# Queries and keys projected channels-first, split into bf16 parts once and stacked by DMA through DRAM

**Profile.** How to read it: one execution, slowest core, us unless ns; L and a number is a source line. 1 busy time by engine, 2 the same in 40 slices (tenths; PEclk the granted TensorE clock), 3 DMA queues, 4 the chain that set the end, 5 groups by cost and what they waited for, 6 DMA issues and landing times. The chain is left out here.

```text
span 227.5 us, 4213 instructions
## 1 busy us (share of the span) xinstructions
PE 193.7 (85%) x1532; PEld 120.5 (53%) x1532; DVE 174.3 (77%) x334; ACT 122.2 (54%) x201; POOL 115.9 (51%) x197
## 2 busy tenths in 40 slices
PE   8398397777396878979899888999999999999992
PEld 3145185444393656657676745565554457554460
DVE  0897999999999687997957977846666684666762
ACT  2047557554476796986868977713333330333330
POOL 8117775555766267666664484524333342433341
PEclk9979979999978899999999999999999999999998
DMA  4892000000000000000000000000000002000002
GB/s 157 292 399 95 1 0 3 1 0 4 0 3 0 0 0 3 4 0 3 0 3 3 1 0 3 1 1 3 0 0 0 3 0 92 0 0 3 0 1 92
DMA packets 4200, 6.67 MB, mean 29 GB/s; under 512 B 1081, under 2 KB 3641, under 8 KB 4052
## 3 DMA queue, kind: packets, MB, share of 16 engines
q1 hardware_dynamic: 3748, 5.98, 7.1%
q10 hardware_dynamic: 432, 0.43, 0.6%
HBM read 5.36 MB, written 1.05 MB: 28 GB/s over the span
## 5 line engine op out<-in xcount | busy, mean ns | idle before, releaser
L382 POOL TENSOR_TENSOR work<-work 128x512 f16<-128x512 f32 (+1 forms) x26 | 30.1, 1158 | 53.5 <-ACT work L526 53.5
L535 ACT ACTIVATE work<-ps 128x512 f32<-128x512 f32 (+1 forms) x26 | 15.5, 595 | 48.2 <-PE ps L1033 48.2
L1033 PE MATMUL ps<-xh,w 128*128 128x512 f16 (+1 forms) x104 | 39.5, 380 | 0.0
L1033 PE MATMUL ps<-xl,w 128*128 128x512 f16 (+1 forms) x104 | 39.4, 379 | 0.0
L626 DVE TENSOR_REDUCE top<-ps 128x2 f32<-128x512 f32 (+1 forms) x48 | 31.6, 686 | 8.6 <-PE ps L906 8.3
L816 DVE SCALAR_TENSOR_TENSOR work<-work,ps 128x512 f32<-128x512 f32 (+1 forms) x26 | 17.8, 686 | 20.3 <-ACT work L535 20.3
L478 ACT ACTIVATE work<-ps 128x768 f32<-128x768 f32 x32 | 25.9, 812 | 10.5 <-PE ps L973 10.2
L350 POOL TENSOR_SCALAR_AFFINE_SELECT work<-work 128x512 f32<-128x512 f32 x32 | 19.7, 640 | 17.5 <-ACT work L478 17.5
L1071 PE MATMUL ps<-w,work 128*128 128x256 bf16 (+1 forms) x208 | 27.0, 273 | 0.4 <-POOL work L382 0.4
L849 PE MATMUL ps<-w_qkvg,work 128*128 128x512 f32 (+1 forms) x64 | 25.9, 539 | 0.9 <-ACT work L414 0.9
L1071 PEld LDWEIGHTS ps<-w,work 128*128 128x128 f16 (+1 forms) x208 | 18.4, 97 | 7.8 <-issue 4.8
(11 more groups left out here) (146 smaller groups left out, 353.9 us busy)
## 6 DMA issues: line engine op xcount, KB each, us to landing
w<-in_w SPq DMA_DIRECT2D x1, 1584.0 KB
out<-att SPq DMA_DIRECT2D x4, 256.0 KB, 2.3
w<-in_w SPq DMA_DIRECT2D x1, 832.0 KB
w_qkvg<-in_wqkvg SPq DMA_DIRECT2D x1, 776.0 KB, 8.3
xin<-in_x SPq DMA_DIRECT2D x1, 768.0 KB, 6.9
b_qkv<-in_bqkv ACTq DMA_DIRECT2D x1, 384.0 KB, 4.3
xin<-in_x SPq DMA_DIRECT2D x1, 256.0 KB, 5.2
w_o<-in_wo SPq DMA_DIRECT2D x1, 256.0 KB, 7.7
```

Source lines behind the costliest of these rows:

```text
L382: pool.tensor_tensor(hp[0:r, 1, v % 4, :], h32[0:r, v % 4, :], hp[0:r, 0, v % 4, :], ALU.subtract).then_inc(hl_done, 1)
L1033: mm = pe.matmul(ps[0:r, k0 + n, :], w_13[:, n, k, j * P:j * P + r], part[:, k, t0:t0 + HALF], start=(k == 0 and m == 0), stop=(k == KT2 - ...
```

**Starting point.**

| | before |
|---|---|
| median of three runs | 228.97 us (228.66 to 229.11) |
| span of the profiled execution | 227.5 us |
| TensorE matmul busy | 193.7 us (85%) |
| VectorE busy | 174.3 us (77%) |
| ScalarE busy | 122.2 us (54%) |
| GpSimd busy | 115.9 us (51%) |
| first exponential of the loop starts | 78.7 us |
| DMA moved | 6.67 MB in 4200 packets |

**Task.**

```python
xn = _layernorm(x)
q = (xn @ Wq + bq).reshape(B, S, H, D)      # B, S, H, D = 4, 256, 16, 16
k = (xn @ Wk + bk).reshape(B, S, H, D)
v = (xn @ Wv + bv).reshape(B, S, H, D)
q = _apply_rope(q, cos, sin)                # pairs of even and odd channels are rotated
k = _apply_rope(k, cos, sin)
scores = einsum('bshd,bthd->bhst', q, k) / sqrt(D)
scores = where(causal, -inf, scores)
out = einsum('bhst,bthd->bshd', softmax(scores), v).reshape(B, S, E) @ Wo + bo
# experts: 8 routed (the best 2 by sqrt(softplus(xn @ gate_w.T)) + gate_b) and 1 shared, each
# silu(xn @ w1.T) * (xn @ w3.T), weighted, then @ w2.T, with 176 inner channels
x = x + out + experts(xn)
```

**Modification.** The projections of q and k are turned round: the weights are the stationary side, so that channels come out on the partitions, with all even channels of all heads in one bank and all odd ones in another, for a whole batch (256 tokens) at a time. ScalarE first copies the weights into that order, and cosines and sines are transposed into tables with channels on the partitions. The rotation then needs no strided halves. Each part is split once, as 128 x 1024 elements for a batch, written to a DRAM scratch, and read back by twelve DMAs of 16 partitions each for a batch, which put it into the rows of q_st and k_st where it is needed. Slots, their copies, their transposes and the evictions of those are gone. The bottom rows of k_st are filled by DMA. The load of the expert weights stands in the DMA queue behind the stacks of batch 0. Norming moves wholly to GpSimd. The working buffers of the first stage lie under the probabilities p_t, so the first exponentials of batch 0 and 1 wait until the parts of batch 2 and 3 are written out.

```diff
+        scratch = nc.dram_tensor("scratch", (BATCH, PARTS, 2, 2 * P, SEQ), BF16)
...
-            sp.dma_start(w_13[:, :, :, :], w13).then_inc(experts_in, 16)
-            sp.dma_start(w_2[:, :, :], w2).then_inc(experts_in, 16)
-            sp.dma_start(pick[:, :], rows_of).then_inc(experts_in, 16)
+            sp.wait_ge(fill_set, 2)
+            sp.dma_start(k_st[PRODUCTS:STACK, :, :, :].rearrange("p b (g h) t -> p (b g) (h t)", h=GH),
+                         filler.unsqueeze(1).to_broadcast([HD, BATCH * GROUPS, 4 * SEQ])).then_inc(zeros_in, 16)
+            sp.wait_ge(zeros_in, 16)
+            for i in range(GH):
+                sp.dma_start(k_st[PRODUCTS + PARTS * i:PRODUCTS + PARTS * (i + 1), :, :, :]
+                             .rearrange("p b (g i) t -> p i (b g) t", i=GH)[:, i],
+                             minus.unsqueeze(1).to_broadcast([PARTS, BATCH * GROUPS, SEQ])).then_inc(picks_in, 16)
+
+            def parts_away(b, n):
+                sp.wait_ge(part_done[n], b + 1)
+                sp.dma_start(scratch[b, n].rearrange("m (e p) t -> p (m e) t", e=2),
+                             parts[b % 2][n].rearrange("p m e t -> p (m e) t")).then_inc(parts_out[n], 16)
+
+            def slots_of(b, n):
+
+                sp.wait_ge(parts_out[n], 16 * (b + 1))
+                for m, (dst, name) in enumerate(((q_st, "q"), (k_st, "k"))):
+                    for s in range(TOPS):
+                        if SLOT_PARTS[name][s] == n:
+                            sp.dma_start(dst[s * HD:(s + 1) * HD, b, :, :].rearrange("p h t -> p (h t)"),
+                                         scratch[b, n, m].rearrange("(d h) t -> d (h t)", h=HEADS)).then_inc(stack_in[b], 16)
+
+            for b in range(BATCH):
+                parts_away(b, 0)
+                parts_away(b, 1)
+                slots_of(b, 0)
+                if b == 0:
+                    sp.dma_start(b_o[:, :], bo.partition_broadcast(P)).then_inc(late_in, 16)
+                    sp.dma_start(b_g[:, :], gate_b.partition_broadcast(P)).then_inc(late_in, 16)
+                    sp.dma_start(tie_s[:, :], tie.partition_broadcast(P)).then_inc(late_in, 16)
+                    sp.dma_start(w_o[:, :, :], wo.rearrange("(k p) n -> p k n", p=P)).then_inc(late_in, 16)
+                parts_away(b, 2)
+                slots_of(b, 1)
+                slots_of(b, 2)
+                if b == 0:
+                    sp.dma_start(w_13[:, :, :, :], w13).then_inc(experts_in, 16)
+                    sp.dma_start(w_2[:, :, :], w2).then_inc(experts_in, 16)
+                    sp.wait_ge(picks_in, 16 * GH)
+                    sp.dma_start(pick[:, :], rows_of).then_inc(experts_in, 16)
             for n in range(TILES // 2):
...
```

```diff
+            def rope(b):
...
+                c, s, to = with_cos[b % 2], with_sin[b % 2], turned[b % 2]
+                pool.tensor_tensor(to[:, :, 0, :], c[:, :, 0, :], s[:, :, 1, :], ALU.subtract).then_inc(roped, 1)
+                pool.tensor_tensor(to[:, :, 1, :], c[:, :, 1, :], s[:, :, 0, :], ALU.add).then_inc(roped, 1)
+
+            def part2(b):
+                pool.wait_ge(part_done[1], b + 1)
+                if b >= 2:
+                    pool.wait_ge(parts_out[2], 16 * (b - 1))
+                pool.tensor_tensor(parts[b % 2][2], rest_of[b % 2], parts[b % 2][1], ALU.subtract).then_inc(part_done[2], 1)
...
+            norm(0)
+            pool.wait_ge(ln_set, 2)
+            norm(1)
+            for b in range(BATCH):
+                if b + 2 < BATCH:
+                    norm(b + 2)
+                rope(b)
+                if b >= 2:
+                    part2(b - 2)
+            part2(BATCH - 2)
+            part2(BATCH - 1)
...
+            def part0(b):
+                act.wait_ge(roped, 2 * (b + 1))
+                if b >= 2:
+                    act.wait_ge(parts_out[0], 16 * (b - 1))
+                act.activation(parts[b % 2][0], turned[b % 2], ACT.Copy).then_inc(part_done[0], 1)
+
+            def part1(b):
+                act.wait_ge(rest_done, b + 1)
+                if b >= 2:
+                    act.wait_ge(parts_out[1], 16 * (b - 1))
+                    act.wait_ge(part_done[2], b - 1)
+                act.activation(parts[b % 2][1], rest_of[b % 2], ACT.Copy).then_inc(part_done[1], 1)
...
+            act.wait_ge(w_in, 16)
+            for e in range(2):
+                for m in range(2):
+                    act.activation(w_turned[:, :, m, e, :].rearrange("p k (f h) -> p k f h", f=FREQS),
+                                   w_qkvg[:, :, m * DIM:(m + 1) * DIM].rearrange("p k (h f e) -> p k e f h", f=FREQS, e=2)[:, :, e],
+                                   ACT.Copy).then_inc(w_turned_set, 1)
+            for b in range(BATCH):
+                if b + 1 < BATCH:
+                    x_parts(b + 1)
+                if b >= 1:
+                    part0(b - 1)
+                if b >= 2:
+                    part1(b - 2)
+            act.wait_ge(abs_done, 1)
+            act.activation(gt[:, 1], gt[:, 0], ACT.Exp, scale=-1.0).then_inc(e_done, 1)
+            part0(BATCH - 1)
+            part1(BATCH - 2)
+            act.wait_ge(u_done, 1)
+            act.activation(gt[:, 3], gt[:, 2], ACT.Ln).then_inc(ln_done, 1)
+
+            act.activation(spare[:, :], gt[:, 0, 0, 0:1], ACT.Exp, scale=-1.0)
+            part1(BATCH - 1)
+            top_turned(0)
 
...
+                elif pair == 0:
+                    for n in range(PARTS):
+                        act.wait_ge(parts_out[n], 16 * (b + 3))
...
```

```diff
+            def turn(b, e):
+
+                dve.wait_ge(odd_ready if e else even_ready, b + 1)
+                if b >= 2:
+                    dve.wait_ge(roped, 2 * (b - 1))
+                for m in range(2):
+                    raw = ps[:, 2 + 2 * (b % 2) + e, m * SEQ:(m + 1) * SEQ]
+                    bias = b_qk[:, 2 * m + e:2 * m + e + 1]
+                    dve.scalar_tensor_tensor(with_cos[b % 2][:, m, e, :], raw, bias, cos_t[:, :], ALU.add, ALU.mult)
+                    last = dve.scalar_tensor_tensor(with_sin[b % 2][:, m, e, :], raw, bias, sin_t[:, :], ALU.add, ALU.mult)
+                last.then_inc(odd_done if e else even_done, 1)
+
+            def values(b):
+                dve.wait_ge(vg_ready, b + 1)
+                dve.tensor_tensor(v_pad[:, 2 * b:2 * b + 2, :, 0:HD], ps[:, 6:8, 0:DIM].rearrange("p s (h d) -> p s h d", h=HEADS),
+                                  b_v.rearrange("p (h d) -> p h d", h=HEADS).unsqueeze(1).to_broadcast([P, 2, HEADS, HD]),
+                                  ALU.add).then_inc(v_done, 1)
+                dve.tensor_copy(z[:, 2 * b:2 * b + 2, :], ps[:, 6:8, DIM:DIM + EXPERTS]).then_inc(z_done, 1)
+
+            def rest(b):
+                dve.wait_ge(part_done[0], b + 1)
+                if b >= 2:
+                    dve.wait_ge(part_done[2], b - 1)
+                dve.tensor_tensor(rest_of[b % 2], turned[b % 2], parts[b % 2][0], ALU.subtract).then_inc(rest_done, 1)
...
+            for b in range(BATCH):
+                turn(b, 0)
+                turn(b, 1)
+                if b == 0:
+                    dve.wait_ge(bv_in, 16)
+                    dve.wait_ge(pads_set, 3)
+                values(b)
+                if b + 1 < BATCH:
+                    x_low(b + 1)
+                if b >= 1:
+                    rest(b - 1)
+            dve.wait_ge(z_done, BATCH)
+            dve.scalar_tensor_tensor(gt[:, 0], z[:, :, :], -1.0, z[:, :, :], ALU.mult, ALU.max).then_inc(abs_done, 1)
+            for n in range(4):
+                row_max(n)
+            rest(BATCH - 1)
+            dve.wait_ge(e_done, 1)
+            dve.tensor_scalar(gt[:, 2], gt[:, 1], 1.0, None, ALU.add).then_inc(u_done, 1)
+            for n in range(4, MAXES * AHEAD):
+                row_max(n)
...
+            def queries_keys(b):
+                pe.wait_ge(xt_done, b + 1)
+                if b == 0:
+                    pe.wait_ge(w_turned_set, 4)
+                for e, ready, used in ((0, even_ready, even_done), (1, odd_ready, odd_done)):
+                    if b >= 2:
+                        pe.wait_ge(used, b - 1)
+                    elif b == 1:
+                        pe.wait_ge(tables_set, 2)
+                    for m in range(2):
+                        for k in range(KT2):
+                            mm = pe.matmul(ps[:, 2 + 2 * (b % 2) + e, m * SEQ:(m + 1) * SEQ], w_turned[:, k, m, e, :],
+                                           xt[b % 2][:, k, :], start=(k == 0), stop=(k == KT2 - 1))
+                    mm.then_inc(ready, 1)
...
+            for b in range(BATCH):
+                queries_keys(b)
+                if b == 0:
+                    pe.wait_ge(wvg_in, 16)
+                if b + 1 < BATCH:
+                    x_turn(b + 1)
+                values_gate(b)
+            for n in range(MAXES * AHEAD):
+                max_scores(n)
+                if n == MAXES:
+                    pe.wait_ge(pads_set, 3)
```

(145 more changed lines are left out.)

230 lines of the change are left out of this document (46 added, 184 removed).

**After the run.** Slower: a run takes 2.0% more time than it did.

| | before | changed |
|---|---|---|
| median of four runs | 228.81 us (228.52 to 229.11) | 233.53 us (232.48 to 234.22) |
| ratio to before | 1 | 1.020 (95% interval 1.017 to 1.023) |
| span of the profiled execution | 227.5 us | 230.7 us (its own time 232.48 us) |
| TensorE matmul busy | 193.7 us | 181.0 us |
| VectorE busy | 174.3 us | 147.9 us |

The change made the kernel 2.0% slower, though every engine has less to do. The profiled execution is the shortest of its four, so its spans show 3.2 us of the 4.7 us between the medians. A ratio leaves out runs more than 1.5% above the fastest of the same kernel, which is four of the ten runs in one experiment.

A forecast was written before the change was run, and what follows sets the result against it. The prediction took the loop's start to be bound by q and k's road through DRAM, with GpSimd's work behind it: 80 us against 78.0, nothing given back later, so 228.97 + 2 = 231.0 us, range 221 to 241.

The forecast's parts named there:

- The side and the place: Whole kernel: slower, chance 0.55 (faster 0.40, same 0.05), decided in the stretch before the softmax loop by when its operands come.
- with nothing given back later: Softmax loop and experts: no further time lost or gained after the loop's start, so 228.97 + 2 = 231.0 us.
- The start: Entry of the softmax loop: TensorE near 76 us at best, taken as 80 us against 78.0 before.
- The range of 76 to 88 us for batch 2's stores: Before the loop: batch 1 and batch 2's stores, some 4 MB after the weights, end near 76 to 88 us.
- low-rate end: Road through DRAM before the loop: at half of 290 GB/s for narrow reads, the transfers end near 88 us.
- The rate of the reads that land on 16 partitions: Reading q and k parts back from DRAM: 290 GB/s with a few round trips, or half that rate.
- The projections: Before the loop: start near 15 us, about 7.5 us a batch on TensorE and VectorE, last batch projected near 46 us.
- The stacks of batch 0: Before the loop: batch 0's parts of q and k are back from DRAM near 50 us.
- The way to a faster kernel: Narrow reads at full rate, spread over the queue's idle time: loop starts near 72 us, kernel 223 us; faster 0.40.
- That second hold: DMA queue after batch 0's stacks: 2.5 MB of expert weights go through until about 59 us, before batch 1.

**Why the prediction was wrong.**

The main cause of the measured slowdown is the DMA queue. Between 38 and 97 us the DMA engines were busy 99% of the time for 11.3 MB (191 GB/s over 59 us), 2.5 MB of it expert weights and nearly all the rest parts of q and k on their way to DRAM and back; the projections and rotations were over at 42.5 us but could not reach the loop, which got its first exponential at 79.8 us where the old kernel had it at 78.7 us. Landing the same reads on 64 or 32 partitions instead of 16 took the kernel from 233.5 us (233.1 us when measured again) to 227.0 us, with scores of other numbers at the same cost; moving only the expert weights to the head of the queue gave a ratio to the old kernel of 0.988 where the changed kernel has 1.018 to 1.020; both together gave 220.7 us, 12.5 us less than the changed kernel beside it, with no other edit. Whether the gain of the first comes from the width of the landing or from the smaller packets that went with it, no run shows.

Point by point:

- **The side and the place were right.** The forecast was a slower kernel, with the front of the loop set by the road through DRAM and not by the engines. The first exponential waited 6.0 us for the stores of batch 2.
- **The step that failed was "with nothing given back later".** The loop's own loss was put at nothing, without a reason. The forecast was 231.0 us, 2 us above the old kernel, all of it from a later start of the loop; measured were 233.53 us, 4.7 us above. In the profile of the result the start of the exponentials cost 1.1 us and the loop lost another 2.1 us, 3.2 us in all; in a second profile of the changed kernel it was 1.4 and 3.0 us. The 2.1 us are 0.8 us while TensorE ran at half its clock after its long idle time, then 1.3 us at the ninth exponential. That one is the first of batch 1, whose room in the probabilities holds the parts of batch 3, and it waited for those stores. (Up to the fourteenth the lag fell again by 0.8 us, and at the fifteenth it was back.) ScalarE's timeline shows the wait:

```profile
95.63 0.81 ACT L510 ACTIVATE work<-ps 128x768 f32<-128x768 f32 x1 [1.22 <-DMA scratch<-work]
```

  In the second profile the ninth exponential fell back 1.1 us: ScalarE stood 1.0 us before it and began at 94.86 us, 0.1 us after the queue had seen the last store of batch 3 land. There the full clock was back at about 81 us and the first eight lost nothing, but it fell again in the loop, and after the ninth the lag grew by another 1.9 us, where the first profile ends with the lag that it had at the ninth. The windows from 104 to 110 us, of the result and then of the second profile, differ in the clock (1.00 and 0.72) after TensorE stood 1.9 us in both; that the clock is the whole of the 1.9 us of lag is not shown:

```profile
104.00:110.00 6.00, 5.23 (x93) 3.76 (x94) 4.27 (x9) 2.62 (x5) 3.03 (x7) 1.00 0.01 3
```

```profile
104.00:110.00 6.00, 5.87 (x80) 3.99 (x82) 2.96 (x8) 2.20 (x4) 2.61 (x7) 0.72 0.01 3
```

  With both repairs of the queue the loop lost 0.1 us. The wait for batch 3 is in the diff, one batch on from the one that was forecast; it was left out of the sum. The 1.5 us by which the median of 4.7 us exceeds the profile's 3.2 us are not traced; the second profile has 4.4 us.
- **The start was taken too late, and this error made up for part of the other.** The forecast put the entry of the loop at 80 us against 78.0. Its first scores came at 77.2 us and its first exponential 1.1 us later than the old kernel's, not 2 us. The range of 76 to 88 us for batch 2's stores held their 79.7 us, 8 us ahead of its low-rate end: the weights were through at 56 us and not 59, and what followed took 23.3 us where the low rate had 29.
- **The rate of the reads that land on 16 partitions was left open between 290 GB/s and half of it.** Measured were 160 to 162 GB/s over a round of stores and reads, 0.55 of 290. The low side was the true one, and the trace of the old kernel had no transfer of that shape to say so.
- **The projections were mis-sized.** The forecast had 7.5 us a batch and the last batch near 46 us. One batch took 3.6 us for q and k and 1.95 us for v and the gate, batches followed 5.7 us apart, and the last was done at 38 us. The stacks of batch 0, forecast for 50 us, came at 49.9 us all the same, so the earlier end is not what moved the time.
- **The way to a faster kernel was real, but not here.** The forecast named reads that run at the full rate, spread over the queue's idle time, as the strongest way to a faster kernel, at 223 us. With wider landing the kernel did get faster than the old one, 227.0 us, and with the expert weights also out of the middle of the queue it took 220.7 us. With the wide landing alone ScalarE still stood 13.3 us for the stores behind the weights. That second hold was in the estimate as a date (weights done at about 59 us, measured 56 us) and not as a cause.
- What made the time vary from run to run in the changed kernel (232.5 to 234.2 us, where the old one had 228.5 to 229.1 us) stays open.

**What to carry to other kernels.**

When work moves from engines to DMA, write down a timetable of the queue as one would for an engine: bytes, the rate for that shape of transfer, and what stands ahead of each transfer that somebody waits for. A large load that nobody needs yet did harm in the middle of such a chain (about 7 us here), and next to none at its head, where the first stores went out 0.4 us later. Reads that land on 16 partitions kept the DMA engines as busy (0.97, at 162 GB/s) as large loads did that moved twice the bytes (1.00, at 318 GB/s). Where buffers are laid under later ones, follow every reuse to its last transfer, as each one is a wait of its own.

**What the runs showed of the hardware.**

- 128 KB reads landing on 16 partitions: a round of 2.36 MB of stores and reads took 14.6 to 14.8 us (about 161 GB/s, DMA engines 0.97 busy). Landing on 64 or 32 partitions, in packets of 2 or 4 KB for 8 KB: 10.9 us (218 GB/s, 0.74 busy).
- A 256 KB store landed in 2.2 us with nothing in the queue but other stores (median of twelve, with 36 of the 48 reads left out), and in about 10 us behind 2.5 MB of loads.
- TensorE's granted clock stood at half from about 42 us until 86 us in one profile and until about 81 us in another of the same kernel. Some 10 us of matmuls at full clock did not keep it up across the 9 us of idle time that followed. In the loop, after a stand of 1.9 us, it stayed full in one profile and fell to 0.50 (106 to 108 us) in the other.
